# Running sums of the tail on one Trainium2 core: a chain over pairs of tiles in place of groups of four

## The chip, the core and the metric

The kernel runs on one core of one Trainium2 chip, as a single program. Its engines are TensorE (PE, with its weight loads PEld), VectorE (DVE), ScalarE (ACT), GpSimd (POOL) and SyncE (SP, which here only issues DMAs). The metric is the device time of one execution in microseconds (us), as the median of several runs. All tensors are float32. A matmul on float32 data appears in the profile as several passes, so that ten matmuls are counted x20 there.

## The reference, cut to what matters

A graph of 100,000 nodes (64 features) and 25,000 edges, sorted by target node, goes through a graph network, a residual and a layer norm, then through a relational graph layer, a residual and a second layer norm:

```python
x = layernorm(x + sage_net(x, edge_index))       # three SAGE layers, batch norms, relus
rel_weight = einsum('rb,bio->rio', coeff, basis) # 32 relations
msg = x[source] @ rel_weight[relation of edge]
out = zeros.at[target].add(msg) / max(in_degree, 1)
x = layernorm(x + out + x @ self_weight + bias)
```

Most nodes are no edge's target: for them both layers need only dense work. The nodes that are a target also need the mean of their edges' messages, and get the second layer norm a second time, over the right sum.

## The kernel before

The kernel is cut into blocks that follow each other. The last, called tail, takes some 915 of the 2762 us. Three things run in it side by side.

**Dense tiles.** There are 196 tiles `d` of 512 nodes (the last is shorter). For each, TensorE multiplies (`dense.tensor`: one matmul of 512 columns, L1894, whose result VectorE adds to a residual, L1985, and the products of L1905 and L1909 into `pU`). ScalarE squares and sums rows of tile d-1 and of tile d-3, takes one square root for both (L1942, L1975) and shifts a later input (L1950), and at the start of its part issues two loads (L1873, L1877; ACTq is ScalarE's own queue of instructions). VectorE (`dense.vector`) adds the residual of tile d+2 (L1985), takes the reciprocal of that square root (L1992), normalises tile d-1 in four instructions (L2000) and tile d-3 in one (L2011). SyncE stores the result.

**Messages by relation**, in 57 groups, at the beginning of the block, with one dense tile in each step.

**Sums over edges**, 49 groups `g` of 4 tiles of 128 edges, from step 62 on. A step G of the loop there holds group g = G - 62 and three dense tiles, which this text calls the first, second and third dense tile of the step. The dense tiles run out in step 106, and the last four groups have steps to themselves. The step's parts for a group are:
- SyncE broadcasts the 512 targets of a group to all partitions (`runs.load`, L250, two buffers), after the stores of the step's dense tiles have been issued.
- VectorE turns them into 0/1 matrices (`runs.select`): who has the same target within the group (R), who continues the last target of the previous tile or group (Q). It does so one step ahead.
- GpSimd has gathered the messages into `M`, in order of the target.
- TensorE multiplies R by the messages into PSUM (`runs.add`) and Q by the last rows of the running sums (`runs.carry`), so that the last edge of a run holds its whole sum.
- VectorE copies what the next link of the chain needs out of PSUM (`runs.keep`), scales the sums to means, adds them to the node's own row and takes moments (these together are `second_sum`; `runs.keep`, `runs.means`, the sum and four BATCH_NORM_STATS2), later combines the moments (`aggregate`, L2627 and L2630), and turns the root into factors (`factors`, L2636 and L2638).
- ScalarE takes the root of the variance (`root`, L2576) when `aggregate` is done, and normalises when `factors` is done (`normalize`, L2581).
- GpSimd scatters the rows to `out` when they are normalised (L2523).

Each engine works strictly in the order in which its part of the program is written, so what sets the time is this order, written out by hand, and the semaphores between the engines. An engine that waits holds up all that stands behind it. Before the change, `GroupSums` does a group's sum in one go: ten matmuls, then four with Q against one kept row per partition, which need only the kept row of the group before. All of `second_sum` stands between the step's first and second dense tile on VectorE, `aggregate` after the third, and ScalarE's `root` after its third; `factors` and `normalize` follow in the next step.

Of the kernel before, what the change touches and what calls it, by code (L numbers as in the profile page):

```python
# [378 lines left out]
def gnn_program(nc, x, src, dst, edge_type_32, Wl0, Wr0, b0, Wl1, Wr1, b1, Wl2, Wr2, b2,  # L379
# [180 lines left out]
    with persistent:  # L560
# [1845 lines left out]
        with ExitStack() as ctx:  # L2406
# [3 lines left out]
            pT = pR[:, 0, 256:512]  # L2410
            runs = GroupSums(makers, dst_rows, dst_col, prev_last, OUT, sums=pR)
            ue = sb("ue", [P, RING, J, OUT + 1])
# [35 lines left out]
            def in_rel(m):  # L2448
                return 0 <= m < R_GROUPS
# [5 lines left out]
            def _(eng):  # L2455
# [13 lines left out]
                for G in range(STEPS):  # L2469
                    g = G - FIRST_SUM  # L2470
                    for d in tiles(G, 4):
                        if dense.exists(d - 4):
                            dense.store(eng, d - 4, d % 4)
                    if G > 0 and in_rel(G + 3):
                        eng.wait_ge(e_sum, G)
                        load_e(G + 3)
                    if in_rel(G - 3):
                        eng.wait_ge(c_M, G - 1)
                        eng.dma_start(msg_tiles[G - 3], msg[:, (G - 3) % 2]).then_inc(m_stored[(G - 3) % 2], 16)
                    if in_sum(g + 2):  # L2480
                        if in_sum(g):
                            eng.wait_ge(runs.selected, (J + 1) * g + J + 1)
                            runs.load(eng, g + 2, g % 2)
                        if g + 2 >= RING:
                            eng.wait_ge(f_o, g + 3 - RING)
                        if g + 2 >= 2:
                            load_y(g + 2)
# [41 lines left out]
            def _(eng):  # L2529
# [17 lines left out]
                def sums(g):  # L2547
                    if g == 0:
                        eng.wait_ge(c_M, R_GROUPS + 1)
                    eng.wait_ge(m_got[g % RING], 16 * J * (g // RING) + 16 * J)  # L2550
                    runs.add(eng, g, g % 2, lambda i: M[:, g * J + i, :])
                    runs.carry(eng, g, g % 2)
                dense.start_tensor(eng)
                for G in range(STEPS):
# [6 lines left out]
                    for d in tiles(G, 0)[1:]:  # L2561
                        dense.tensor(eng, d, d % dense.SLOTS)
                    if in_rel(G - 2):
                        products(G - 2)

            @block.scalar
            def _(eng):
# [17 lines left out]
                for G in range(STEPS):  # L2585
# [10 lines left out]
                    if in_sum(g - 1):  # L2596
                        normalize(1, g - 1, y[:, (g - 1) % RING], M[:, (g - 1) * J:g * J, :], f_o)
                    for d in tiles(G, 3)[1:]:
                        dense.scalar(eng, d, d % dense.SLOTS)
                    if in_rel(G):  # L2600
                        root(0, G)
                    if in_sum(g):
                        root(1, g)

            @block.vector
            def _(eng):
# [49 lines left out]
                def second_sum(g):  # L2656
                    slot = g % RING
                    runs.keep(eng, g, g % 2)
                    runs.means(eng, g % 2, A3[:], weight_col, g)
                    eng.wait_ge(runs.read, g + 3)  # L2660
# [7 lines left out]
                for G in range(STEPS):  # L2668
# [3 lines left out]
                    if in_sum(g - 1):  # L2672
                        factors(1, g - 1)
                    if in_rel(G - 3):
# [7 lines left out]
                    if in_rel(G):  # L2682
                        aggregate(0, G)
                    if in_sum(g):
                        second_sum(g)
                    for d in tiles(G, 3)[1:]:
                        dense.vector(eng, d, d % dense.SLOTS)
                    if in_sum(g):
                        aggregate(1, g)
                    if dense.n + 2 in tiles(G, 3):  # L2690
# [24 lines left out]
```

## Time and profile before

| what | us |
|---|---|
| median of 3 runs | 2760.11 (2756.62 to 2760.66) |
| the profiled execution, its own time | 2763.92 |
| its span in the profile | 2761.9 |
| PE busy, DVE busy, ACT busy, POOL busy in the span | 2371.9, 1854.1, 1378.4, 1732.6 |

Busy shares are means over blocks with different limits. The change touches only steps 62 to 110 of the tail, about 2187 to 2747 us of the span. So they are read there: first the busy times of that stretch, then who waits for whom in it, then one step instruction by instruction on the engines that wait.

### The profile page before, as it was taken

What the parts mean: (1) busy time and instruction counts of PE and PEld (TensorE: products, weight loads), DVE (VectorE), ACT (ScalarE), POOL (GpSimd) and SP (SyncE); (2) the same over time, 40 slices, a digit from 0 to 9 for tenths busy, and PEclk for the clock granted to TensorE, in tenths of its full rate; (3) what the DMA queues carried; (4) which work ended last, traced back from release to release, by engine and by line L of the source; (5) the groups of instructions that cost most, each with busy time, mean ns of one, the idle gap of its engine ahead of it and who ended that gap; (6) DMA issues with size and microseconds to landing.
All of it is one profiled execution on the core that took longest, in us unless ns stands there. A gap on an engine that the chain in (4) does not pass through costs nothing. (4 is left out here: it accounts for less than half of the span.)

```text
span 2761.9 us, 56006 instructions
## 1 busy us (share of the span) xinstructions
PE 2371.9 (86%) x13955; PEld 1750.8 (63%) x13955; DVE 1854.1 (67%) x6299; ACT 1378.4 (50%) x5453; POOL 1732.6 (63%) x1824
## 2 busy tenths in 40 slices
PE   2798999887999999788969999967777899999995
PEld 1786878784555555433427777755555677777775
DVE  2555656664555555455567888858887788888885
ACT  0111111113555555444434555538888777777773
POOL 0877776763666666477216776657777477777534
PEclk9999999998999999999989999979999999999996
DMA  4675766775888888688756777756666666666651
GB/s 151 188 210 143 209 173 193 203 196 165 277 275 275 275 275 274 206 240 236 211 158 219 233 231 231 223 165 170 176 179 168 171 192 190 186 182 185 187 155 57
DMA packets 544539, 554.88 MB, mean 201 GB/s; under 512 B 173850, under 2 KB 388089, under 8 KB 543379
## 3 DMA queue, kind: packets, MB, share of 16 engines
q1 hardware_dynamic: 345969, 340.35, 39.9%
q10 hardware_dynamic: 143520, 150.69, 17.6%
q0 software_dynamic: 54848, 61.56, 10.2%
q8 instruction: 75, 1.23, 0.2%
q14 instruction: 127, 1.04, 0.1%
HBM read 338.40 MB, written 215.16 MB: 200 GB/s over the span
## 5 line engine op out<-in xcount | busy, mean ns | idle before, releaser
L954 ACT ACTIVATE sums_xT<-sums_pRel,b_pair 128x256 f32<-128x256 f32 x196 | 92.8, 474 | 481.5 <-PE sums_pRel L1018 477.4
L1577 DVE BATCH_NORM_STATS2 statD<-layer_pH 128x512 f32 (+1 forms) x196 | 136.6, 697 | 217.8 <-PE layer_pH L1473 217.8
L2523 POOL DMA_INDIRECT out<-tail_M,out_idx x196 | 197.4, 1007 | 130.3 <-issue 124.8
L2145 POOL DMA_INDIRECT u_by_rel<-layer_ue,rel_pos x196 | 206.9, 1056 | 110.8 <-issue 108.0
L2499 POOL DMA_INDIRECT tail_A<-agg,tail_ue x228 | 219.3, 962 | 91.0 <-issue 73.4
L1439 POOL DMA_INDIRECT layer_Z<-agg,layer_idx x196 | 188.0, 959 | 133.3 <-DMA layer_Z<-x_src 79.0
L937 POOL DMA_INDIRECT sums_Z<-in_x,sums_dst_i x196 | 205.4, 1048 | 82.2 <-issue 62.0
L1909 PEld LDWEIGHTS tail_pU<-U_h,tail_dh 128*128 128x128 f32 x1568 | 240.4, 194 | 21.7
L2511 POOL DMA_INDIRECT tail_M<-msg_by_rel,rel_pos x196 | 192.4, 982 | 89.1 <-issue 55.8
L1909 PE MATMUL tail_pU<-U_h,tail_dh 128*128 128x128 f32 x1568 | 241.4, 277 | 0.0
L1905 PE MATMUL tail_pU<-U_x,tail_xT 128*128 128x256 f32 (+1 forms) x784 | 238.2, 386 | 1.2 <-DVE tail_dh L1985 1.2
L1894 PE MATMUL tail_dH<-tail_dh,tail_Wr1s 128*128 128x512 f32 x392 | 212.0, 624 | 31.3 <-DVE tail_dh L1985 27.9
L925 POOL DMA_INDIRECT sums_xs<-in_x,sums_src_i x196 | 198.2, 1011 | 60.1 <-issue 59.8
L1473 PE MATMUL layer_pH<-layer_h0d,Wr1T 128*128 128x512 f32 x392 | 214.4, 629 | 6.3 <-DVE statD L1577 1.3
L1942 ACT ACTIVATE tail_sq<-tail_pU 128x64 f32<-128x64 f32 (+1 forms) x784 | 162.9, 220 | 86.0 <-issue 80.5
L1905 PEld LDWEIGHTS tail_pU<-U_x,tail_xT 128*128 128x128 f32 (+1 forms) x784 | 135.8, 194 | 96.0 <-issue 90.7
L1942 ACT ACTIVATE tail_sq<-tail_y 128x64 f32<-128x64 f32 (+1 forms) x784 | 191.1, 263 | 0.0
L1664 POOL DMA_INDIRECT A_pre<-agg,slot_idx x148 | 140.0, 946 | 70.4 <-issue 48.6
L2000 DVE SCALAR_TENSOR_TENSOR tail_y<-tail_pU,tail_dr,biasC_row 128x64 f32<-128x64 f32 (+1 forms) x784 | 168.4, 277 | 6.9
L219 ACT ACTIVATE layer_agg_out<-layer_run_kept,weight_col 128x128 f32<-128x128 f32 x196 | 78.7, 402 | 180.9 <-DVE layer_run_kept L214 178.3
L1985 DVE SCALAR_TENSOR_TENSOR tail_dh<-tail_dH,tail_shift,tail_dh 128x512 f32<-128x512 f32 x196 | 145.1, 740 | 32.4 <-PE tail_dH L1894 32.2
L1942 ACT ACTIVATION_READ_ACCUMULATOR tail_sq<-tail_y 128x1 f32 (+1 forms) x784 | 163.2, 208 | 0.0
(374 smaller groups left out, 6519.8 us busy)
## 6 DMA issues: line engine op xcount, KB each, us to landing
h_dense<-layer_h0d SPq DMA_DIRECT2D x195, 256.0 KB
tail_dh<-h_dense ACTq DMA_DIRECT2D x187, 256.0 KB
layer_run_dst_tile<-dst_flat SPq DMA_DIRECT2D x98, 256.0 KB
h_dst<-bn_h SPq DMA_DIRECT2D x98, 256.0 KB
sums_xd<-in_x SPq DMA_DIRECT2D x195, 128.0 KB
xT_dense<-sums_xT ACTq DMA_DIRECT2D x195, 128.0 KB
layer_xT<-xT_dense SPq DMA_DIRECT2D x195, 128.0 KB
out<-tail_o SPq DMA_DIRECT2D x195, 128.0 KB
```

Source lines behind the costliest of these rows:

```text
L925: eng.indirect_dma_start(xs[:, slot, j, 0:IN], None, x, bass.IndirectOffsetOnAxis(ap=src_i[:, t:t + 1], axis=0))\
L937: eng.indirect_dma_start(Z[:, slot, j, 0:IN], None, x, bass.IndirectOffsetOnAxis(ap=dst_i[:, t:t + 1], axis=0))\
L1439: eng.indirect_dma_start(Z[:, slot, j, IN:P], None, agg0, bass.IndirectOffsetOnAxis(ap=idx[:, slot, j:j + 1], axis=0))\
L1473: eng.matmul(pH1[:, 0:w], Wr1T[:], h0d[:, slot % 4, 0:w], start=True, stop=True).then_inc(d_h1, 1)
L1894: eng.matmul(self.pH1[:, slot % 2, 0:w], self.Wr1s[:], self.h0[:, slot, 0:w], start=True, stop=True)\
L1905: eng.matmul(bank[:, h * 256:(h + 1) * 256], self.xT[:, slot, h * p:(h + 1) * p], U_x[:], start=True, stop=False)
L1909: ins = eng.matmul(bank[:, q * P:(q + 1) * P], self.h2[:, slot % 4, (2 * k + h) * p:(2 * k + h + 1) * p], U_h[:], start=False, stop=k == 1)
L1942: ins = eng.activation(junk[0:p, d % 2, q, :], rows[:, q, :], ACT.Square, accum_out=self.sum[0:p, at_slot, norm, q:q + 1])
L2145: eng.indirect_dma_start(u_by_rel, bass.IndirectOffsetOnAxis(ap=rel_pos[:, t:t + 1], axis=0), ue[:, slot, j, :], None).then_inc(scattered[ ...
L2499: eng.indirect_dma_start(A[:, slot, j, :], None, agg2, bass.IndirectOffsetOnAxis(ap=ue[:, slot, j, OUT:].bitcast(I32), axis=0))\
L2511: eng.indirect_dma_start(M[:, t, :], None, msg_by_rel, bass.IndirectOffsetOnAxis(ap=rel_pos[:, t:t + 1], axis=0))\
L2523: eng.indirect_dma_start(out, bass.IndirectOffsetOnAxis(ap=out_idx[:, t:t + 1], axis=0), M[:, t, :], None, bounds_check=N_NODES - 1, oob_i ...
```

## The change

The tail uses `PairSums` (until now used in the block before it) in place of `GroupSums`. The chain then has two links in each group, one for each pair of tiles. The instructions of a link:

```python
def add(self, eng, g, slot, i, message):          # TensorE, pair i of group g: 3 matmuls
    pair = 2 * g + i
    eng.wait_ge(self.selected, 6 * g + 3 * i + 3)
    if pair >= 2:
        eng.wait_ge(self.copied, pair)            # the bank's last link has been copied out
...
def carry(self, eng, g, slot, i):                 # TensorE: 2 matmuls
    eng.wait_ge(self.copied, 2 * g + i + 1)       # the link before has been copied out
...
def keep(self, eng, g, slot, i):                  # VectorE: one copy of 128 columns
    eng.wait_ge(self.summed, 2 * g + i + 1)
...
def means(self, eng, g, slot, to, weight_col):    # VectorE: reads the copies, not PSUM
    eng.wait_ge(self.copied, 2 * g + 3)
```

`select` has six instructions (256, 128 and 256 columns, twice) in place of five (512, 384, 256, 128 and 512). TensorE has 6 and 4 matmuls in each group where it had 10 and 4. The last two of the ten, the second link's `carry`, stand behind the step's dense tiles.

```diff
-            runs = GroupSums(makers, dst_rows, dst_col, prev_last, OUT, sums=pR)
+            runs = PairSums(makers, dst_rows, dst_col, prev_last, OUT, sums=pR)
...
-                            eng.wait_ge(runs.selected, (J + 1) * g + J + 1)
+                            eng.wait_ge(runs.selected, 6 * g + 6)
...
-                    runs.add(eng, g, g % 2, lambda i: M[:, g * J + i, :])
-                    runs.carry(eng, g, g % 2)
+                    for i in range(2):
+                        runs.add(eng, g, g % 2, i, lambda j: M[:, g * J + j, :])
+                    runs.carry(eng, g, g % 2, 0)
...
                     for d in tiles(G, 0)[1:]:
                         dense.tensor(eng, d, d % dense.SLOTS)
+                    if in_sum(G - FIRST_SUM):
+                        runs.carry(eng, G - FIRST_SUM, (G - FIRST_SUM) % 2, 1)
...
                     if in_sum(g - 1):
-                        normalize(1, g - 1, y[:, (g - 1) % RING], M[:, (g - 1) * J:g * J, :], f_o)
+                        root(1, g - 1)
                     for d in tiles(G, 3)[1:]:
                         dense.scalar(eng, d, d % dense.SLOTS)
+                    if in_sum(g - 1):
+                        normalize(1, g - 1, y[:, (g - 1) % RING], M[:, (g - 1) * J:g * J, :], f_o)
                     if in_rel(G):
                         root(0, G)
-                    if in_sum(g):
-                        root(1, g)
...
-                    runs.keep(eng, g, g % 2)
-                    runs.means(eng, g % 2, A3[:], weight_col, g)
+                    runs.keep(eng, g, g % 2, 1)
+                    runs.means(eng, g, g % 2, A3[:], weight_col)
...
                     if in_sum(g - 1):
-                        factors(1, g - 1)
+                        second_sum(g - 1)
...
                     if in_rel(G):
                         aggregate(0, G)
+                    if in_sum(g - 1):
+                        aggregate(1, g - 1)
                     if in_sum(g):
-                        second_sum(g)
-                    for d in tiles(G, 3)[1:]:
+                        runs.keep(eng, g, g % 2, 0)
+                    for d in tiles(G, 3)[1:2]:
                         dense.vector(eng, d, d % dense.SLOTS)
-                    if in_sum(g):
-                        aggregate(1, g)
+                    if in_sum(g - 1):
+                        factors(1, g - 1)
+                    for d in tiles(G, 3)[2:]:
+                        dense.vector(eng, d, d % dense.SLOTS)
```

On VectorE, a piece of a step before, from the end of one step's third dense tile to the second dense tile of the next. `tail_dh`, `tail_dr`, `tail_y` and `tail_o` are the four parts of a dense tile, `tail_run_R` and `tail_run_Q` the select, `tail_run_kept` the keep, `tail_mv` the aggregate and `tail_std` the factors.

```order
L2627 BN_AGGR tail_mv<-tail_stats 128x2 x4
L2630 TENSOR_SCALAR tail_mv<-tail_mv 128x4
L2636 RECIPROCAL tail_std<-tail_std 128x4
L2638 SCALAR_TENSOR_TENSOR tail_std<-tail_mv,tail_std 128x4
L262 TENSOR_SCALAR tail_run_R<-tail_run_dst_tile,dst_col 128x512
...
L264 TENSOR_SCALAR tail_run_Q<-tail_run_dst_tile,prev_last 128x512
L1985 SCALAR_TENSOR_TENSOR tail_dh<-tail_dH,tail_shift,tail_dh 128x512
...
L2011 TENSOR_TENSOR tail_o<-tail_y,tail_dr 128x256
L291 COPY tail_run_kept<-tail_pR 128x64
L297 TENSOR_TENSOR tail_A<-tail_pR,weight_col 128x256
L2620 BN_STATS tail_stats<-tail_ye 128x6 x4
L1985 SCALAR_TENSOR_TENSOR tail_dh<-tail_dH,tail_shift,tail_dh 128x512
```

The same place after:

```order
L369 COPY tail_run_kept<-tail_pR 128x128
L375 TENSOR_TENSOR tail_A<-tail_run_kept,weight_col 128x256
L2665 TENSOR_TENSOR tail_ye<-tail_ye,tail_A 128x256
L2623 BN_STATS tail_stats<-tail_ye 128x6 x4
L336 TENSOR_SCALAR tail_run_R<-tail_run_dst_tile,dst_col 128x256
...
L340 TENSOR_SCALAR tail_run_Q<-tail_run_dst_tile,prev_last 128x256
L1985 SCALAR_TENSOR_TENSOR tail_dh<-tail_dH,tail_shift,tail_dh 128x512
...
L2011 TENSOR_TENSOR tail_o<-tail_y,tail_dr 128x256
L2630 BN_AGGR tail_mv<-tail_stats 128x2 x4
L2633 TENSOR_SCALAR tail_mv<-tail_mv 128x4
L369 COPY tail_run_kept<-tail_pR 128x128
L1985 SCALAR_TENSOR_TENSOR tail_dh<-tail_dH,tail_shift,tail_dh 128x512
```

What moved: the second link's copy, the means and the moments stand with the select ahead of the first dense tile, and the aggregate behind that tile; a copy for the first link has come in behind the aggregate, and the factors have gone from ahead of the select to between the second and third dense tile.

On ScalarE, a step before, from the root on (`tail_std` is the root, `tail_M` the normalize, the other rows are dense tiles):

```order
L2576 ACTIVATE tail_std<-tail_mv 128x4
L1873 DMA tail_xT<-xT_dense 128x256
L1877 DMA tail_dh<-h_dense 128x512
L1942 ACTIVATE tail_sq,tail_dsum<-tail_pU 128x64 x4
...
L1950 ACTIVATE tail_xT<-tail_xT,tail_shift 128x256
L2581 ACTIVATE tail_M<-tail_ye,tail_std 128x64 x4
L1873 DMA tail_xT<-xT_dense 128x256
```

The same engine after, from the root on to the next root:

```order
L2579 ACTIVATE tail_std<-tail_mv 128x4
L1873 DMA tail_xT<-xT_dense 128x256
...
L1950 ACTIVATE tail_xT<-tail_xT,tail_shift 128x256
L1873 DMA tail_xT<-xT_dense 128x256
...
L1950 ACTIVATE tail_xT<-tail_xT,tail_shift 128x256
L2584 ACTIVATE tail_M<-tail_ye,tail_std 128x64 x4
L1873 DMA tail_xT<-xT_dense 128x256
...
L2579 ACTIVATE tail_std<-tail_mv 128x4
```

What moved: the root stands behind the first dense tile of a step, where it stood behind the third, and the normalize behind the third, where it stood behind the first. Between two roots ScalarE has the same instructions in both.

## Rows read from the trace of the kernel before

**Rows 1.** Busy us: PE, PEld, DVE, ACT, POOL; then PE clock, DMA share.

```profile
2187.00:2680.00 493.00, 464.21 (x2887) 384.34 (x2885) 413.88 (x1638) 373.80 (x2416) 341.69 (x345) 1.00 0.63 185
```

**Rows 2.** Who waited for whom, same stretch: us in total, times, longest.

```profile
ACT tail_std L2576 <- DVE tail_mv L2630: 66.7, 40, 2.6
...
DVE tail_run_R L262 <- DMA tail_run_dst_tile<-dst_flat: 31.5, 33, 2.3
```

**Rows 3.** Timeline, ScalarE, root to root of one step: start, us, engine, instruction, [idle before].

```profile
2488.66 0.20 ACT L2576 ACTIVATE tail_std<-tail_mv 128x4 f32<-128x4 f32 x1 [1.59 <-DVE tail_mv L2630]
...
2491.51 0.30 ACT L1975 ACTIVATE tail_dstd<-tail_dsum,eps_col 128x8 f32<-128x8 f32 x1
...
2495.38 0.30 ACT L1975 ACTIVATE tail_dstd<-tail_dsum,eps_col 128x8 f32<-128x8 f32 x1
...
2498.26 0.30 ACT L1975 ACTIVATE tail_dstd<-tail_dsum,eps_col 128x8 f32<-128x8 f32 x1
...
2500.55 0.20 ACT L2576 ACTIVATE tail_std<-tail_mv 128x4 f32<-128x4 f32 x1 [1.59 <-DVE tail_mv L2630]
```

**Rows 4.** Timeline, VectorE, the same step.

```profile
2488.90 0.18 DVE L2636 RECIPROCAL tail_std<-tail_std 128x4 f32<-128x4 f32 x1 [0.27 <-ACT tail_std L2576]
...
2489.73 1.27 DVE L262 TENSOR_SCALAR tail_run_R<-tail_run_dst_tile,dst_col 128x512 f32<-128x512 int32 x4 [0.46 <-DMA tail_run_dst_tile<-dst_flat]
...
2491.32 0.74 DVE L1985 SCALAR_TENSOR_TENSOR tail_dh<-tail_dH,tail_shift,tail_dh 128x512 f32<-128x512 f32 x1
2491.98 0.19 DVE L1992 RECIPROCAL tail_dr<-tail_dstd 128x8 f32<-128x8 f32 x1
...
2493.32 0.22 DVE L291 COPY tail_run_kept<-tail_pR 128x64 f32<-128x64 f32 x1
...
2495.71 0.20 DVE L1992 RECIPROCAL tail_dr<-tail_dstd 128x8 f32<-128x8 f32 x1
...
2499.94 0.37 DVE L2627 BATCH_NORM_AGGREGATE tail_mv<-tail_stats 128x2 f32<-128x6 f32 x4
```

**Rows 5.** Timeline, VectorE, the block before the tail, where PairSums runs already.

```profile
1500.50 0.28 DVE L369 COPY layer_run_kept<-layer_run_sums 128x128 f32<-128x128 f32 x1
...
1502.33 0.41 DVE L2333 COPY layer_msg<-layer_pO 128x256 f32<-128x256 f32 x1
...
1504.83 0.29 DVE L369 COPY layer_run_kept<-layer_run_sums 128x128 f32<-128x128 f32 x1 [0.35 <-PE layer_run_sums L361]
1505.04 0.39 DVE L336 TENSOR_SCALAR layer_run_R<-layer_run_dst_tile,dst_col 128x256 f32<-128x256 int32 x1
...
1506.52 0.41 DVE L2375 TENSOR_TENSOR layer_y<-layer_pY,bias_row 128x256 f32<-128x256 f32 x1
```

**Rows 6.** Timeline, VectorE: the aggregate's last instruction in groups 0 and 41.

```profile
2198.60 0.17 DVE L2630 TENSOR_SCALAR tail_mv<-tail_mv 128x4 f32<-128x4 f32 x1
...
2691.63 0.17 DVE L2630 TENSOR_SCALAR tail_mv<-tail_mv 128x4 f32<-128x4 f32 x1
```

**Rows 7.** Timeline, TensorE: a group's matmuls and two dense tiles behind them.

```profile
2487.10 2.34 PE L277 MATMUL tail_pR<-tail_M,tail_run_R 128*128 128x64 f32 x20
...
2490.18 1.08 PE L1894 MATMUL tail_dH<-tail_dh,tail_Wr1s 128*128 128x512 f32 x2
...
2492.84 1.02 PE L1894 MATMUL tail_dH<-tail_dh,tail_Wr1s 128*128 128x512 f32 x2
```

**Rows 8.** Timeline, the end: root of group 44, first scatters of groups 44 and 48.

```profile
2719.33 0.20 ACT L2576 ACTIVATE tail_std<-tail_mv 128x4 f32<-128x4 f32 x1 [5.10 <-DVE tail_mv L2630]
...
2722.97 1.22 POOL L2523 DMA_INDIRECT out<-tail_M,out_idx  x1 [2.38 <-issue]
...
2747.65 0.98 POOL L2523 DMA_INDIRECT out<-tail_M,out_idx  x1 [1.12 <-issue]
```

**Rows 9.** Timeline, TensorE, then busy times as in rows 1, in the last steps.

```profile
2716.30 4.50 PE L277 MATMUL tail_pR<-tail_M,tail_run_R 128*128 128x64 f32 x20 [5.05 <-issue]
...
2710.00:2720.00 10.00, 4.95 (x24) 4.79 (x23) 6.21 (x31) 2.99 (x15) 5.30 (x6) 0.50 0.33 98
```

## The prediction

> **What bounds the kernel now.** I read the busy times of the stretch with sums and three dense tiles per step first [rows 1]. TensorE is busy 464 of 493 us at full clock (granted clock 1.00, the 2.4 GHz level), VectorE 414, ScalarE 374. TensorE looks like the bound, but the table of waits says otherwise: in all 40 steps of the stretch ScalarE waits for VectorE's aggregate before it can take the root, 66.7 us in all, and VectorE waits 31.5 us for the load of the targets ahead of its select [rows 2]. So the reader should look at one step on these two.
>
> ScalarE, root to root, takes 11.89 us [rows 3]. From the root to the square root of the first dense tile it needs 2.85 us (two DMA issues, then squares); the second follows at 6.72 (the normalize lies between), the third 2.88 later; then it waits 1.59 for VectorE. That wait is a closed loop: VectorE can invert only after the third tile's square root, about 0.33 us after its start (2495.38 to 2495.71) [rows 3, 4], then normalises, which is 1.34 from inverse to the next block (2491.98 to 2493.32), then aggregates, 0.61 to the next root (2499.94 to 2500.55). 2.85 + 3.87 + 2.88 + 0.33 + 1.34 + 0.61 = 11.88. Neither TensorE nor any DMA is in this sum. What VectorE does between the root and the third square root fits into the gaps that ScalarE leaves: factors (2488.90 to 2489.73 less the 0.46 wait, 0.37), select 1.59 and residual 0.66 run while ScalarE does the first tile's squares [rows 4]. Over 41 steps the mean step is (2691.63 - 2198.60) / 41 = 12.03 us [rows 6], so late loads and long DMA issues cost some 0.14 a step on top.
>
> **TensorE's part of the change.** Four matmuls of a group go. Fourteen take 3.08 us (2487.10 to 2490.18) [rows 7], so 0.22 each and 0.9 a step. They lie beside the loop, so they gain nothing now. What hides this is that TensorE has slack: 3.08 + 3 x 2.66 = 11.1 of 12.0. A wait comes in: `add` of the second pair needs the previous group's second copy, which VectorE makes only at its next step's start, and the step's second and third dense tiles queue behind it on TensorE. I lay the step out below and find that it doesn't decide.
>
> **VectorE's instructions.** PairSums' prices stand in the block before [rows 5]. The select takes 1.48 us (1505.04 to 1506.52), a gain of 0.11. Copy, means, sum and moments take 1.83 (1500.50 to 1502.33); the means now wait for the copy. The extra copy takes 0.21 (1504.83 to 1505.04). By its columns alone the select would shrink more: 1280 of 1792 columns of 1.59 us are 1.14. I take 1.48, since those rows are the very instructions. The Trainium skill ("VectorE: DVE Perf Modes", section on the TRN2 errata) says that an instruction with operands in SBUF pays a fixed latency each time, so six short ones lose what fewer columns save; with 1.14 instead, the step below would be 0.34 shorter and the forecast 14 us lower. The rows agree with the rule.
>
> **The order, which is the main term.** ScalarE has the same instructions from root to root, and again the aggregate closes the loop, now behind the first dense tile. What changed is what VectorE has to do in each gap. Take the root as time 0.
> - VectorE then does the first link's copy (0.21) and the second tile's residual (0.66): 0.9. Then it must wait for ScalarE's square root of the second tile, which stands behind the root: 2.85 + 0.33 = 3.18. That leaves 2.3 us of VectorE idle, where before factors and select filled it.
> - Second tile 1.34, factors 0.37, residual 0.66: 5.55. The third tile's square root is 2.88 after the second's: 3.18 + 2.88 = 6.06, another 0.5 idle. Normalising: 7.40.
> - Copy, means, sum, moments 1.83: 9.23. Select 1.48: 10.71. Residual of the first tile 0.66: 11.37. Its square root has long been there: ScalarE's whole work between two roots is 11.89 - 1.59 = 10.3.
> - First tile 1.34, aggregate 0.61: **13.32 us** to the next root.
>
> So VectorE is now late where ScalarE was: the 1.83 and 1.48 stand together ahead of the first tile, in series with its normalisation, on which the root waits. ScalarE's wait grows from 1.6 to about 3 us. Bounds: without the wait at the third tile, 12.8. With the load late, more. SyncE issues it behind the store of the tile that VectorE finishes second; before, the select was due some 3.8 us behind that point (0.66 + 0.5 idle + 1.34 + 0.61 + 0.27 + 0.37) and then waited 31.5 / 40 = 0.8 on average, 2.3 at most [rows 2]; now it is due 0.37 + 0.66 + 0.5 + 1.34 + 1.83 = 4.7 behind it. So 0.9 more is hidden and about 0.2 a step is left at worst. The former gain is real, but it falls on a loop that no longer waits there. I take 13.4, nearest to the sum with a little of this, and keep 12.8 and 13.9 as ends.
>
> TensorE at 13.4: its second copy comes at about 7.4 + 0.3 = 7.7. Then 5 matmuls (1.1), two dense tiles held also by the residual at 11.4, so the third tile starts at about 11.7 and ends at 14.3, the last carry 0.45 later, then the next first tile to about 17.4 = 4.0 of the next step, 3 matmuls, and an idle wait of some 2.9 to 7.7. The results that VectorE and ScalarE want are there 3 us or more ahead. So this wait costs nothing; if VectorE's share fell by 3 us, it would.
>
> **The ends.** Start: step 62 has no moments to take yet, so ScalarE is in the first tile of step 63 sooner, but there meets the first group's moments; a wash. Steps 63 to 104 make 41 intervals: 41 x (13.4 - 12.03) = +56 us. In the end a group's root comes about half a step later than its sum: once more copy, means and select (0.2 + 1.8 + 1.5 and the carry's wait), about +4; the two steps with cut tiles cost about +1 each. Before, the last four scatters follow at (2747.65 - 2722.97) / 4 = 6.2 us [rows 8], and a group of the new loop without dense tiles is about 5.4 (0.2 + 0.6 + carry 0.9 at half clock + 1.83 + 1.48 + 0.6), but GpSimd has four scatters of 1.3 and a start to do, near 6; gain at most 1 to 3. Together +6, from 0 to +10. GpSimd's order is unchanged, and it waits for work.
>
> Sum: +62 us on the profiled execution's own 2763.9 gives 2826. That execution lies 3.8 above the median; on the median of 2760.1 the forecast is **2822 us**.
>
> **Rivals.**
> 1. Faster. If VectorE's late arrival were absorbed, ScalarE's own loop would keep its 11.89 and the load's wait would be gone: 41 x (11.89 - 12.03) = -6, end -1 to -4, 2752 us. For it: the chain of before runs through ScalarE [rows 3] and the 31.5 us of waits are real [rows 2]. Against: it needs 13.3 - 11.9 = 1.4 us of VectorE's serial work to vanish or to move into the 2.3 us of idle behind the root, and its order has nothing to put there. Chance 0.07.
> 2. Slower, but by less: copy, means and moments or the select overlap more than the rows of the block before say, or ScalarE's square roots come 0.3 closer. Step 12.3 to 12.8: +17 to +38, 2770 to 2798. Chance 0.08.
> 3. The clock. At the end TensorE idles 5.05 us and its ten matmuls then take 4.50 in place of 2.34, at a granted clock of 0.50, the 1.2 GHz level [rows 7, 9]. The new idle wait of 2.9 us a step could bring that into the whole stretch; TensorE's 10.3 us of work would be about 20, the step about 20: +7.5 x 41, about 3130 us. Against it: the pause is little over half of the 5.05, and a short dip is covered by the 2.9 itself. Chance 0.04. The Trainium skill ("TensorE: Matmul & The Clock Gate", section "What's actually happening") calls the throttled state the default that activity releases, which speaks for watching this wait; if that state held throughout, the time would be this rival's.
> 4. No change, 2755 to 2765: half of the cost and a gain at the end cancel. Chance 0.02.
>
> **How the numbers follow.** Forecast's case (step 12.8 to 13.9, 2798 to 2843): 0.79. With rival 2, and leaving out 0.13 on the other sides, the range is 2785 to 2845. Slower by over 0.2% (5.5 us, about what a measurement of this kernel can tell from none): 0.79 + 0.08 + 0.04 = 0.91. Same 0.02, faster 0.07.
>
> **What would show it.** In the profile after: the aggregate's last instruction every 13.4 us in steps 63 to 104; ScalarE's wait for it about 3 us a step, 120 in all; VectorE idle about 2.3 us before the reciprocal of each step's second tile and 0.5 before the third's, almost none before the first's; the wait for the targets' load under 10 us in all; TensorE with one idle wait of near 3 us ahead of the second pair's matmuls, and a clock of 1.00. The prediction is wrong if VectorE isn't idle behind the root, or if TensorE's carry or the pair wait is what VectorE's copies wait for.

## The result and the profile after

| | before | after |
|---|---|---|
| median, us | 2758.36 (2751.96 to 2760.66, 4 runs) | 2824.94 (2820.63 to 2827.5, 4 runs) |
| profiled execution, own time and span | 2763.92 and 2761.9 | 2823.11 and 2821.1 |
| mean step, groups 0 to 41 | 12.03 | 13.68 |

The kernel became slower: the ratio is 1.0244, with a 95% interval of 1.022 to 1.0267.

The busy times of the whole stretch with sums and three dense tiles per step, columns as in [rows 1]:

```profile
2187.00:2740.00 553.00, 476.45 (x2499) 381.08 (x2498) 412.47 (x1696) 367.57 (x2376) 327.42 (x335) 0.88 0.55 162
```

VectorE and ScalarE have as much to do as in [rows 1] (412 against 414 us, 368 against 374), and take 553 us for it in place of 493. The time is in waits. The waits of the same stretch, as in [rows 2]:

```profile
ACT tail_std L2579 <- DVE tail_mv L2633: 133.7, 40, 4.3
DVE tail_dr L1992 <- ACT tail_dstd L1975: 113.3, 78, 2.7
...
PE tail_pR L352 <- DVE tail_run_kept L369: 74.9, 40, 3.3
...
DVE tail_run_R L336 <- DMA tail_run_dst_tile<-dst_flat: 10.4, 21, 1.0
```

ScalarE waits for the aggregate twice as long as in [rows 2] (133.7 us, 66.7 before); VectorE waits for ScalarE's square roots; the load's wait has fallen from 31.5 to 10.4. One step on VectorE, from aggregate to aggregate, to be laid beside [rows 4]:

```profile
2485.12 0.17 DVE L2633 TENSOR_SCALAR tail_mv<-tail_mv 128x4 f32<-128x4 f32 x1
2485.20 0.29 DVE L369 COPY tail_run_kept<-tail_pR 128x128 f32<-128x128 f32 x1
2485.41 0.74 DVE L1985 SCALAR_TENSOR_TENSOR tail_dh<-tail_dH,tail_shift,tail_dh 128x512 f32<-128x512 f32 x1
2488.51 0.20 DVE L1992 RECIPROCAL tail_dr<-tail_dstd 128x8 f32<-128x8 f32 x1 [2.36 <-ACT tail_dstd L1975]
...
2491.39 0.20 DVE L1992 RECIPROCAL tail_dr<-tail_dstd 128x8 f32<-128x8 f32 x1 [0.51 <-ACT tail_dstd L1975]
...
2492.74 0.28 DVE L369 COPY tail_run_kept<-tail_pR 128x128 f32<-128x128 f32 x1
...
2494.56 0.34 DVE L336 TENSOR_SCALAR tail_run_R<-tail_run_dst_tile,dst_col 128x256 f32<-128x256 int32 x1
...
2495.01 0.47 DVE L340 TENSOR_SCALAR tail_run_Q<-tail_run_dst_tile,prev_last 128x256 f32<-128x256 int32 x1
...
2496.12 0.74 DVE L1985 SCALAR_TENSOR_TENSOR tail_dh<-tail_dH,tail_shift,tail_dh 128x512 f32<-128x512 f32 x1
2496.78 0.18 DVE L1992 RECIPROCAL tail_dr<-tail_dstd 128x8 f32<-128x8 f32 x1
...
2498.11 0.37 DVE L2630 BATCH_NORM_AGGREGATE tail_mv<-tail_stats 128x2 f32<-128x6 f32 x4
2498.51 0.17 DVE L2633 TENSOR_SCALAR tail_mv<-tail_mv 128x4 f32<-128x4 f32 x1
```

And the same step on ScalarE, as in [rows 3]:

```profile
2485.32 0.20 ACT L2579 ACTIVATE tail_std<-tail_mv 128x4 f32<-128x4 f32 x1 [2.91 <-DVE tail_mv L2633]
...
2488.17 0.30 ACT L1975 ACTIVATE tail_dstd<-tail_dsum,eps_col 128x8 f32<-128x8 f32 x1
...
2491.06 0.30 ACT L1975 ACTIVATE tail_dstd<-tail_dsum,eps_col 128x8 f32<-128x8 f32 x1
...
2494.93 0.30 ACT L1975 ACTIVATE tail_dstd<-tail_dsum,eps_col 128x8 f32<-128x8 f32 x1
...
2498.72 0.21 ACT L2579 ACTIVATE tail_std<-tail_mv 128x4 f32<-128x4 f32 x1 [3.09 <-DVE tail_mv L2633]
```

The step takes 13.39 us. VectorE stands idle for 2.36 us behind the root, because the square root of the second tile stands behind the root on ScalarE. From its third tile on, VectorE is then never idle, and ScalarE has the first tile's square root ready at 2495.2, 1.6 us before VectorE comes to use it. Whatever VectorE has to do between 2492.74 and 2496.12 (second link, moments, select: 3.38 us) delays the aggregate, and so the next root, by its full length.

The two ends of the 41 steps (compare [rows 6]):

```profile
2193.16 0.17 DVE L2633 TENSOR_SCALAR tail_mv<-tail_mv 128x4 f32<-128x4 f32 x1
...
2754.00 0.17 DVE L2633 TENSOR_SCALAR tail_mv<-tail_mv 128x4 f32<-128x4 f32 x1
...
2806.91 0.98 POOL L2523 DMA_INDIRECT out<-tail_M,out_idx  x1 [0.30 <-issue]
```

(2754.00 - 2193.16) / 41 = 13.68 us, and 41 x (13.68 - 12.03) = +67.8 us. The last row is the first scatter of the last group: 52.9 us behind the 41 steps, where it was 56.0 before (2747.65 - 2691.63) [rows 6, 8], so the end gained 3.1.

At the beginning the last copy of the messages by relation serves as a mark. Before:

```profile
2166.79 0.42 DVE L2653 COPY tail_msg<-tail_pR 128x256 f32<-128x256 f32 x1 [0.25 <-PE tail_pR L2543]
```

And after:

```profile
2155.88 0.42 DVE L2656 COPY tail_msg<-tail_pR 128x256 f32<-128x256 f32 x1 [0.24 <-PE tail_pR L2543]
```

From it to the first aggregate it takes 37.3 us, where it took 31.8, so +5.5. All that lies ahead of the mark went 10.9 us faster in this execution, in blocks that the change doesn't touch. -10.9 + 5.5 + 67.8 - 3.1 = +59.3, which is the difference of the two executions' own times (59.2). What the change itself did is thus +70.2 in these two executions and +66.6 between the medians.

### The profile page after: what moved, and what is told of

The parts are those of the page before. It is cut to its first block and busy times, and to the rows that moved or that the text cites. A ratio compares the mean times of both kernels' runs of the same rounds, so it can differ in the third digit from the quotient of the medians.

```text
span 2821.1 us, 55416 instructions
## 1 busy us (share of the span) xinstructions
PE 2383.0 (84%) x13563; PEld 1743.2 (62%) x13563; DVE 1861.0 (66%) x6397; ACT 1378.4 (49%) x5453; POOL 1720.8 (61%) x1824
## 5 line engine op out<-in xcount | busy, mean ns | idle before, releaser
L1909 PEld LDWEIGHTS tail_pU<-U_h,tail_dh 128*128 128x128 f32 x1568 | 254.0, 203 | 26.6
L1905 PE MATMUL tail_pU<-U_x,tail_xT 128*128 128x256 f32 (+1 forms) x784 | 256.3, 411 | 0.0
L1909 PE MATMUL tail_pU<-U_h,tail_dh 128*128 128x128 f32 x1568 | 251.1, 285 | 0.0
L1894 PE MATMUL tail_dH<-tail_dh,tail_Wr1s 128*128 128x512 f32 x392 | 236.4, 690 | 4.0 <-issue 2.4
L1905 PEld LDWEIGHTS tail_pU<-U_x,tail_xT 128*128 128x128 f32 (+1 forms) x784 | 148.2, 210 | 110.3 <-issue 107.0
```

What stands on the lines that cost most here:

```text
L1894: eng.matmul(self.pH1[:, slot % 2, 0:w], self.Wr1s[:], self.h0[:, slot, 0:w], start=True, stop=True)\
L1905: eng.matmul(bank[:, h * 256:(h + 1) * 256], self.xT[:, slot, h * p:(h + 1) * p], U_x[:], start=True, stop=False)
L1909: ins = eng.matmul(bank[:, q * P:(q + 1) * P], self.h2[:, slot % 4, (2 * k + h) * p:(2 * k + h + 1) * p], U_h[:], start=False, stop=k == 1)
```

## The experiments

The theory was: VectorE's serial work between the second link's copy and the aggregate closes a loop with ScalarE's root, and nothing else matters. The rivals were: TensorE's new wait (or the clock that falls behind it) costs the time; the pair sums cost it by their own instructions; the load of the targets costs it. Step times below are means over the 41 intervals between aggregates of groups 0 to 41, as above. In experiments, the waits are those of 2187 to 2617 us.

**Undo the place of one piece: the select, `e1_select_late`.** The changed kernel; the select stands behind the aggregate and the first link's copy, in the gap behind the root.

```diff
                     second_sum(g - 1)
-                    if in_sum(g + 1):
-                        runs.select(eng, g + 1, (g + 1) % 2, (g + 1) // 2)
...
                     runs.keep(eng, g, g % 2, 0)
+                    if in_sum(g + 1):
+                        runs.select(eng, g + 1, (g + 1) % 2, (g + 1) // 2)
```

> The changed kernel with one move: VectorE's select stands behind the first link's copy (behind the aggregate) and no longer ahead of the first dense tile. Theory (order on VectorE and ScalarE): the select's 1.5 us fill the idle 2.4 us behind the root, the step falls from 13.7 to about 11.9 (ScalarE's loop again), the wait for the targets' load goes to zero, time about 2755 us, 65 to 75 below the changed kernel. Rival P (TensorE's new wait for the second copy, and the lower clock behind it, set the time): the wait for the copy stays where it is, so at most 10 us are gained, about 2815. Rival C (the pair chain itself, its extra copy, latency and instructions, costs the time): no gain, 2825.

Measured: 2750.74 us (2746.41 to 2756.43), ratio to before 0.9973 (0.9958 to 0.9987). The step is 11.93 us, ScalarE's own loop again. Its waits:

```profile
ACT tail_std L2579 <- DVE tail_mv L2633: 56.5, 35, 2.4
```

That is 1.6 us each, as in the step of [rows 3], and no wait for the load is left. The step is 1.75 us shorter than the changed kernel's. The select's 1.48 has left the serial path, and the load's wait of 10.4 / 41 = 0.25 with it; the fall ends there because ScalarE's own loop of 11.88 takes over. The pair sums themselves and their extra copy are all still in this kernel, TensorE still waits for the copy (31.1 us in 22 times, where the changed kernel has 58.7 in 32), its mean clock in the stretch is 0.93 where it was 1.00 before the change, and the kernel is no slower than before.

**Undo the place of the other piece: the aggregate, `e5_aggr_early`.** The changed kernel; the aggregate stands directly behind the moments, not behind the first dense tile.

```diff
                     second_sum(g - 1)
+                    if in_sum(g - 1):
+                        aggregate(1, g - 1)
...
                     aggregate(0, G)
-                    if in_sum(g - 1):
-                        aggregate(1, g - 1)
```

> The changed kernel with one move: VectorE's aggregate stands directly behind the moments, ahead of the select and of the first dense tile, and no longer behind that tile. Theory: ScalarE finds the variance ready when it comes to the root, so neither waits for the other there; the step falls to about 10.6 to 11.2 us (ScalarE's 10.3 and VectorE's 10.4 of work), time about 2700 to 2725 us, below the kernel before the change. Rival P: TensorE's wait for the second copy holds the step at 13 or more, over 2800. Rival C: no gain beyond 10 us.

Measured: 2711.48 us (2704.28 to 2713.52), ratio 0.9824 (0.9788 to 0.9859). The step falls to 11.04 us. Select, residual and the first tile's normalisation no longer lie between the third tile's square root and the root, and the loop opens:

```profile
ACT tail_std L2579 <- DVE tail_mv L2633: 14.1, 28, 0.9
DVE tail_run_R L336 <- DMA tail_run_dst_tile<-dst_flat: 13.8, 20, 1.6
```

With e1 this settles the mechanism: either of two opposite moves, neither of which takes an instruction away, gives back all of the loss or more.

**TensorE's wait, `e3_pe_wait_moved`.** The changed kernel; the second pair's matmuls and the first carry stand one dense tile later on TensorE, so that the copy they wait for is long made.

```diff
-                    for i in range(2):
-                        runs.add(eng, g, g % 2, i, lambda j: M[:, g * J + j, :])
+                    runs.add(eng, g, g % 2, 0, lambda j: M[:, g * J + j, :])
+
+                def rest(g):
+                    runs.add(eng, g, g % 2, 1, lambda j: M[:, g * J + j, :])
                     runs.carry(eng, g, g % 2, 0)
...
-                    for d in tiles(G, 0)[1:]:
+                    for d in tiles(G, 0)[1:2]:
                         dense.tensor(eng, d, d % dense.SLOTS)
+                    if in_sum(G - FIRST_SUM):
+                        rest(G - FIRST_SUM)
+                    for d in tiles(G, 0)[2:]:
+                        dense.tensor(eng, d, d % dense.SLOTS)
```

> The changed kernel with another order on TensorE alone: the second pair's matmuls and the first link's two stand behind the step's second dense tile and no longer ahead of it, so that TensorE does not meet the second copy too early. Theory: TensorE is not in the loop that sets the step; its idle time moves elsewhere, the granted clock may rise, the time stays at 2825 within 6 us. Rival P: TensorE's wait and the halved clock behind it are the cost, so the time falls by 30 to 60 us, to 2765 to 2795.

Measured: 2830.91 us (2829.01 to 2837.91), ratio 1.0263 (1.0229 to 1.0297), step 13.77. That is 0.2% above the changed kernel. TensorE's wait for the copy (58.7 us in the same window of the changed kernel) is gone from the table, and it waits for the next dense tile instead:

```profile
PE tail_dH L1894 <- DVE tail_dh L1985: 78.3, 47, 3.5
```

So TensorE is idle because the loop is long, wherever it stands; the place of the wait is no cause.

**The pair sums, `e2_group_new_order`.** The changed kernel with its new order, but with `GroupSums` as before: all ten matmuls at once, one copy of 64 columns, means out of PSUM, a select of five instructions, no first link's copy and no second carry.

```diff
-            runs = PairSums(makers, dst_rows, dst_col, prev_last, OUT, sums=pR)
+            runs = GroupSums(makers, dst_rows, dst_col, prev_last, OUT, sums=pR)
...
-                    if in_sum(g):
-                        runs.keep(eng, g, g % 2, 0)
```

> The order of the changed kernel on VectorE and ScalarE, but with the sums as one chain over groups of four, as before the change: fourteen matmuls, one copy of 64 columns, five instructions of select. Theory: the order alone costs nearly all, step about 13.3 (13.7 less 0.2 for the missing copy and 0.27 for the shorter copy and means, plus 0.1 for the select), time about 2810 us. Rival C (the pair chain costs the time): about 2760. Rival P: TensorE has no wait for a second copy between its matmuls, but a wait for the group's copy ahead of its four, so it expects 2790 to 2825.

Measured: 2837.72 us (2834.72 to 2840.3), ratio 1.0293 (1.0258 to 1.0327); I had expected about 2810. The step is 13.87 us, its shortest among those with three full tiles 13.15, where the changed kernel's is 13.21. The direction of the answer is clear, since the new order costs this much with either kind of sum. But my estimate was wrong: I had counted the extra copy of 0.21 us as serial, and it lies in VectorE's idle time behind the root, where it costs nothing. The shortest step is 0.06 below the changed kernel's, and that is what VectorE's rows between the second link's copy and the residual give (3.13 us there, 3.19 in the shortest step of the changed kernel). The mean is longer because of waits. The load's wait was longer in this kernel:

```profile
DVE tail_run_R L262 <- DMA tail_run_dst_tile<-dst_flat: 13.3, 20, 1.8
```

In 31 steps that is 0.43 each, where the changed kernel has 9.7 in the same window, 0.31 each. And ScalarE's issues of a load (L1877), usually 0.46 us, ran longer more often, by 0.26 us a step in the mean where the changed kernel has 0.07; the square root behind such an issue comes late (rows in the section on the forecast). Together these cover the 0.19 between the two steps. Why the issues ran longer here, no run shows.

**The load of the targets, `e8_load_early`.** The changed kernel; SyncE issues the load at the beginning of its part of a step, ahead of the three stores, each of which waits for a tile.

```diff
+                    if in_sum(g + 2) and in_sum(g):
+                        eng.wait_ge(runs.selected, 6 * g + 6)
+                        runs.load(eng, g + 2, g % 2)
                     for d in tiles(G, 4):
                         if dense.exists(d - 4):
                             dense.store(eng, d - 4, d % 4)
...
-                        if in_sum(g):
-                            eng.wait_ge(runs.selected, 6 * g + 6)
-                            runs.load(eng, g + 2, g % 2)
```

> The changed kernel with one move on SyncE: the load of the next targets is issued at the start of a step, ahead of the stores of its dense tiles. The step of the changed kernel is 13.2 us where nothing is late, 13.68 on average. Theory: the load's waits (0.25 us a step) are paid in full now, since VectorE is the late engine, so the time falls by about 10 us, to about 2815. Other: the load's waits are hidden by other waits, no change, 2825; the rest of the 0.46 is VectorE's own instructions running longer.

Measured: 2815.38 us (2809.14 to 2818.31), ratio 1.0209 (1.0188 to 1.023). The step is 13.40 us, and the load's wait is gone from the table. So the load made 0.28 of the changed kernel's 13.68, and 13.4 of it is the loop.

**The same cure on the kernel before, `e4_before_aggr_early`.** If the place of the aggregate is what counts, the kernel before should gain too when its aggregate stands one dense tile sooner, ahead of the third tile.

```diff
-                    for d in tiles(G, 3)[1:]:
+                    for d in tiles(G, 3)[1:2]:
                         dense.vector(eng, d, d % dense.SLOTS)
                     if in_sum(g):
                         aggregate(1, g)
+                    for d in tiles(G, 3)[2:]:
+                        dense.vector(eng, d, d % dense.SLOTS)
```

> The kernel before the change (sums over groups of four) with one move: VectorE's aggregate stands ahead of the step's third dense tile and no longer behind it, ScalarE's root stays behind its third tile. Theory (the bound of both kernels is the wait of ScalarE's root for an aggregate that stands behind a dense tile's normalisation): ScalarE's wait of 1.6 us a step goes, then TensorE's 11.1 us of work is next, step 11.2 to 11.6 in place of 12.03, time 2725 to 2740 us. If TensorE were the bound of the kernel before: no change, 2758.

Measured: 2780.7 us (2776.93 to 2789.38), ratio 1.0094 (1.0066 to 1.0121): slower, against my expectation. The step is 12.61. The table of waits has another one at its top:

```profile
DVE tail_run_R L262 <- DMA tail_run_dst_tile<-dst_flat: 89.0, 34, 3.9
ACT tail_std L2576 <- DVE tail_mv L2630: 68.8, 33, 2.5
```

SyncE's queue in one step tells why (start, duration of the issue):

```profile
2503.30 3.89 SPq L1887 DMA_DIRECT2D out<-tail_o  x2
2507.23 0.43 SPq L250 DMA_DIRECT2D tail_run_dst_tile<-dst_flat  x1
...
2509.36 0.34 SPq L1887 DMA_DIRECT2D out<-tail_o  x1
```

And VectorE's rows of the same step:

```profile
2499.59 1.29 DVE L262 TENSOR_SCALAR tail_run_R<-tail_run_dst_tile,dst_col 128x512 f32<-128x512 int32 x4 [2.57 <-DMA tail_run_dst_tile<-dst_flat]
...
2506.41 0.42 DVE L2011 TENSOR_TENSOR tail_o<-tail_y,tail_dr 128x256 f32<-128x256 f32 x1
...
2512.31 1.48 DVE L262 TENSOR_SCALAR tail_run_R<-tail_run_dst_tile,dst_col 128x512 f32<-128x512 int32 x4 [2.69 <-DMA tail_run_dst_tile<-dst_flat]
```

The load stands on SyncE's queue behind the store of the second tile, which VectorE finishes at 2506.83. It is issued at 2507.23 and its data are used at 2512.31. Behind the issue VectorE has only the third tile and the factors, 2.4 us, to do in the meantime. What used to lie there too and hid the load (the pause for the third tile's square root, the aggregate, the way to the root and back) stands ahead of it now or is gone. So a new loop closes over the transfer: 7.24 us from the select to the end of the second tile, 0.40 to the issue, 5.08 to the next select, together the 12.72 us between the two selects.

**Both, `e11_before_aggr_load` and `e12_before_load`.** The kernel before with e4's move of the aggregate and e8's of the load; and with the load's move alone.

> The kernel before with two edits: the aggregate between the step's second and third dense tile, and the load of the targets issued at the start of SyncE's part of a step, ahead of the stores. With the aggregate moved alone the step was 12.6 us and VectorE waited 88 us in 430 for that load. Theory (the load was the only thing that took the gain of the loop): that wait goes, ScalarE no longer waits for the root, and the step falls to TensorE's own work, 11.1 us, or a little above: 11.2 to 11.5, which is 41 x (11.35 - 12.03) = -28, so 2722 to 2738 us. Rival (the root's wait for VectorE stays, since the residual of the first tile and what TensorE gives it come too late): the step stays at 11.9 or more and the time at 2750 or more.

> The kernel before with the load of the targets issued ahead of the stores, and nothing else. Theory (ScalarE and VectorE's loop of 11.88 us sets the step, and the load's wait of 0.8 us lies mostly in what VectorE waits anyway behind its select): step 11.92, time 41 x (11.92 - 12.03) = -5, about 2753 us. Rival (the load's wait is in the loop with its whole 0.8 us): step 11.3, 2730 us.

Measured: e11 2707.89 us (2704.19 to 2710.48), ratio 0.9811 (0.9788 to 0.9835), step 10.92; e12 2751.07 us (2747.93 to 2761.97), ratio 0.9977 (0.9963 to 0.9991), step 11.98. In e12 the loop stays as it was, and the load's wait turns out to have been almost free, as the theory said; the step is 0.06 longer than it gave. In e11 neither the root nor the load is waited for, and the bound is another one. Its busy times, and then the wait that took over:

```profile
2187.00:2617.00 430.00, 430.00 (x2742) 361.45 (x2741) 386.25 (x1578) 354.04 (x2319) 326.27 (x328) 1.00 0.70 204
```

```profile
ACT tail_sq L1942 <- PE tail_pU L1909: 58.2, 39, 1.5
```

TensorE is busy for all of 430 us. I had put its work at 11.1 us per step; it is 10.92 when nothing interrupts it, so e11 came out 14 us below the lower end of what I expected.

**The best version, `e9_aggr_load_early` and `e10_aggr_load_pe`.** The changed kernel with e5's and e8's edits; and with e3's too.

> The changed kernel with both: the aggregate directly behind the moments, and the load issued at the step's start. Theory: 11.04 us a step without the load's waits (12 us in the stretch) is about 10.75, time 2695 to 2702 us.

> The kernel of the run before this one, with TensorE's second pair and first link behind the second dense tile. Theory: with the step near 10.8, all three engines are close to their work (10.3 to 10.4), so here TensorE's order may count by up to 0.2 us a step either way: 2690 to 2710 us.

Measured: e9 2697.32 us (2690.74 to 2703.59), ratio 0.979 (0.9763 to 0.9817), step 10.56; e10 2695.37 us (2687.76 to 2699.63), ratio 0.9777 (0.9751 to 0.9804), step 10.52. Both are about 2% faster than the kernel before, and 4.5% faster than the changed one; between the two there is no difference that these runs can tell. The busy times of e9:

```profile
2187.00:2617.00 430.00, 420.27 (x2527) 342.70 (x2527) 409.15 (x1706) 370.49 (x2401) 326.85 (x330) 1.00 0.72 209
```

TensorE and VectorE are both near the whole span. Here the pair sums can pay: TensorE has four matmuls less per group, and e9's step is 0.36 us below e11's, where TensorE with its fourteen is the bound. The two kernels differ in their order too, and no run has groups of four in e9's order, so how much of the 0.36 is the pair sums' is not shown.

## Why the forecast held, and which of its terms missed

The forecast of 2822 us stands against 2824.94, in a range of 2785 to 2845, and the sign was given 0.91. The mechanism was right. That the forecast is only 2.9 us off is partly luck, since the steps missed by +11.8 and the ends by -3.6 (below), the medians differ by 66.6 where the two profiled executions give 70.2, and the median of the kernel before came out 1.8 lower than the 2760.1 on which the forecast stands.

- **What bounded the kernel before**: the loop of ScalarE's root and VectorE's aggregate, not TensorE. Right: e11 removes the loop's wait and the load's and is 1.9% faster with TensorE's work unchanged; e12 shows the load alone to be worth 6 us between medians and 0.04 a step, within the prediction's 0.14 a step for late loads and long issues together.
- **The main term, the step's floor of 13.32**: right. The shortest step with full tiles is 13.21, the one shown 13.39. Idle 2.36 and 0.51 us stand where 2.3 and 0.5 were given. The block from the second link's copy to the select's start is 1.82 (1.83 given); the select's own 1.56 was 0.08 more than the 1.48 taken from the other block, and in the shortest steps it is 1.43. The Trainium skill ("VectorE: DVE Perf Modes", section on the TRN2 errata) holds that short instructions on SBUF operands each pay a fixed latency; the rows agree, since 1280 columns in place of 1792 took 1.43 us at the least and not the 1.14 that their number would give.
- **The allowance above the floor**: mis-sized. The term was "I take 13.4, nearest to the sum with a little of this". That left 0.08 us a step; the mean shows 0.36. The load's wait made most of it: 0.28 by e8, 0.25 by the table, where the prediction had said "about 0.2 a step is left at worst" and then counted less than half of it. Its sign, "under 10 us in all", was just missed (10.4). The trace has the rest too. Against the shortest step, the mean of the 40 steps with full tiles has 0.08 us more in the select (1.51, last section), and 0.09 more ahead of the reciprocals of the second and third tile, because one of ScalarE's DMA issues ahead of the square root took longer than its usual 0.46 us. One such place, where VectorE is idle 1.25 us in place of 0.51:

```profile
2392.54 1.20 ACTq L1877 DMA_DIRECT2D tail_dh<-h_dense  x1
```

```profile
2396.08 0.20 DVE L1992 RECIPROCAL tail_dr<-tail_dstd 128x8 f32<-128x8 f32 x1 [1.25 <-ACT tail_dstd L1975]
```

Over 41 steps the term was +56 and measured +67.8.
- **The ends**: given as +6, from 0 to +10, which is the +4 and the +2 alone; with the gain of 1 to 3 that is named beside them they make +3 to +5. Measured: +5.5 at the start and -3.1 at the end, +2.4 together. Two parts were placed wrongly. The delay of half a step between a group's sum and its root was counted at the end, and it shows at the start, where the first aggregate comes 5.5 us later. And the gain of the last groups, given as "at most 1 to 3", was 3.1 with the cut tiles' cost already in it. The first scatters of two groups there:

```profile
2791.30 0.98 POOL L2523 DMA_INDIRECT out<-tail_M,out_idx  x1 [0.45 <-issue]
...
2796.59 0.98 POOL L2523 DMA_INDIRECT out<-tail_M,out_idx  x1 [0.44 <-issue]
```

They are 5.3 us apart, where "near 6" was given for GpSimd's share and 6.2 was measured before [rows 8].

- **ScalarE's wait**: "about 3 us a step, 120 in all" was 3.3 and 133.7, larger by the same 0.3 a step as the whole step.
- **TensorE's wait costs nothing**: right, by e3, and by e1, which keeps about half of it at no loss. The table shows one wait per step, 74.9 us in 40, so 1.9 on average and not near 3; up to 3.3. The margin was given too large: the prediction has TensorE's results ready "3 us or more ahead". In the step shown, these are the product that TensorE ends just behind the root, and ScalarE's first square behind the root, which the profile has waiting for it:

```profile
2484.99 0.61 PE L1909 MATMUL tail_pU<-U_h,tail_dh 128*128 128x128 f32 x4
```

```profile
2486.21 0.22 ACT L1942 ACTIVATE tail_sq<-tail_pU 128x64 f32<-128x64 f32 x1 [0.69 <-PE tail_pU L1909]
```

The product is done at 2485.60, 0.6 us before the square. The 0.69 us costs nothing, because before the change the two DMA issues behind the root kept ScalarE from the same square just as long, 0.68 us.
- **A clock of 1.00**: wrong. It was 0.88 in the stretch. The third rival's mechanism does occur, but only for a part of a step, and what it costs TensorE is paid out of its idle time: e1 runs at a mean clock of 0.93 and has ScalarE's step of 11.9 as the kernel before has at 1.00. The rows are in the last section. The rival's price, a step of 20 us, needed the low level throughout.
- **The first rival (faster)** asked for 1.4 us of serial work to move into the idle 2.3 us behind the root, and the prediction said that the order has nothing to put there. e1 puts the select there, and gets a step of 11.93 us and 2751 us, where this rival named 11.89 and 2752. The condition was right, and so was the price.

The two effects of +11.8 and -3.6 against the sum for the steps and the ends account for the 8 us between +62 and +70.2.

## What to carry to other kernels

When two engines hand work back and forth, look for the instruction that closes the loop and list what stands, on its engine, between the last input it waits for and that instruction: all of that is paid in series, and an engine's idle time elsewhere in the step is no help. Moving a piece out of that stretch is worth its full length until another loop takes over (here the select's 1.5 us of 13.7), moving the closing instruction ahead of other work can be worth more (2.6 us for the aggregate), and moving a piece into the stretch costs as much, though no engine gets more to do. Before moving a link earlier, ask which transfer was hidden by the wait that will go: a DMA issued behind other waiting issues on its queue takes the place of the wait (e4), and has to move first.

## What the runs showed of the hardware

**The granted clock falls for a part of a step.** TensorE's rows in the step shown above:

```profile
2490.66 0.61 PE L1909 MATMUL tail_pU<-U_h,tail_dh 128*128 128x128 f32 x4
...
2493.16 0.41 PE L352 MATMUL tail_pR<-tail_M,tail_run_R 128*128 128x64 f32 x2 [1.27 <-DVE tail_run_kept L369]
...
2494.30 1.88 PE L1894 MATMUL tail_dH<-tail_dh,tail_Wr1s 128*128 128x512 f32 x2
2495.98 1.06 PE L1905 MATMUL tail_pU<-U_x,tail_xT 128*128 128x256 f32 x2
```

The granted clock of four stretches in the same step, columns as in [rows 1]:

```profile
2485.00:2491.00 6.00, 6.00 (x37) 4.84 (x35) 3.43 (x14) 4.65 (x35) 4.48 (x6) 1.00 0.56 175
...
2493.00:2494.00 1.00, 0.84 (x8) 0.87 (x8) 0.93 (x3) 1.00 (x11) 0.91 (x1) 1.00 0.93 272
2494.00:2497.00 3.00, 3.00 (x10) 1.77 (x9) 2.93 (x14) 1.54 (x10) 2.09 (x4) 0.57 0.50 177
2497.00:2499.00 2.00, 2.00 (x12) 1.79 (x11) 1.97 (x12) 0.21 (x1) 1.69 (x2) 0.79 0.11 35
```

After an idle wait of 1.27 us the engine ran on at the 2.4 GHz level for about 1.1 us, then fell to the 1.2 GHz level while it was busy without a pause, and came back some 3 us later (0.57 and 0.79 are means of stretches that hold both levels). A matmul of 512 columns took 1.88 us there and 1.08 in [rows 7]. I had held so short a wait to be harmless. The Trainium skill ("TensorE: Matmul & The Clock Gate", section "What's actually happening") says that the low level is the default and that activity lifts it; the rows agree that the level follows what went before, and not what the engine does at the moment. The length of a single wait doesn't settle it. Over 2187 to 2617 us TensorE waited 33 times for VectorE in e5, up to 2.2 us, at a mean clock of 1.00, and 22 times in e1, up to 2.0 us, at 0.93. What does settle it stays open.

**The broadcast of 512 targets takes 5.1 us from issue to use** when VectorE waits for it, by the rows of e4; in the 39 waits of e4 between 2187 and 2680 us it was 4.2 to 6.3. VectorE needs 2.0 us for a dense tile (0.66 + 1.34 in the prediction's terms), so a load issued behind the second tile can't be hidden by the third alone.

**The same instruction takes longer at times.** A select of 256 columns takes 0.34 us in most places and 0.47 in one (2495.01 in the step shown above), with the same operands. No run here says what disturbs it.
